# Split one-pass projections and a batchwise first normalisation in the prologue of a decoder layer

### What is the reference?

```python
x = x + attn(layernorm(x), Wq, bq, Wk, bk, Wv, bv, Wo, bo)       # causal, 16 heads
x = x + xattn(layernorm(x), ctx, mask)                           # 512 context tokens
x = x + ffn(layernorm(x), router, gate_up, down)                 # 16 experts, top 4

# in attn, with X the normalised tokens (2 x 256 x 256):
Q = (X @ Wq.T + bq).reshape(B, S, H, d_head) * scale
K = (X @ Wk.T + bk).reshape(B, S, H, d_head) * scale
V = (X @ Wv.T + bv).reshape(B, S, H, d_head)
```

### What does the change do?

The keys', queries' and values' weights and the turned tokens are split into high and low parts (fp32r), and each projection becomes the sum of three products. The split of the weights is shared by ScalarE and GpSimd; the turned tokens go to XH (ScalarE) and XL (VectorE) in place of xT. The statistics and reciprocal deviations are taken for one sequence after the other, and the number of warm matmuls goes from 14 to 10. The addition of the output bias moves behind the first low keys on GpSimd. On VectorE the second keys are taken ahead of the first low queries, and the first values behind the first mask. ScalarE starts the high queries after the first of their two halves. The numbers of three semaphore waits further back shift by one, and new semaphores are declared; the diff leaves these out.

```diff
--- before.py
+++ after.py
@@ -93,7 +93,7 @@
 
         xb = sb("xb", [P, NC, D])
         xn = sb("xn", [P, NC, D])
-        xT = sb("xT", [P, KD, T])
+        wqkv_high, wqkv_low = (sb(n, [P, 3, KD, D], F32R) for n in ("wqkv_high", "wqkv_low"))
         kT = sb("kT", [P, KD, T])
         qpar = sb("qpar", [P, KD, 2, T])
         vp = sb("vp", [P, NC, H, HP])
@@ -304,14 +305,28 @@
             def rstds(n):
 
                 chunks = slice((n - 1) % B * QC, (n - 1) % B * QC + QC)
-                pool.wait_ge(stat_done, n + 1)
+                pool.wait_ge(stat_done, n + 2)
                 g.tensor_tensor(rstd[:, chunks], ve[:, chunks], half[:, chunks], ALU.pow).then_inc(rstd_done, 1)
 
-            pool.wait_ge(row_in, 16)
-            for c in range(NC):
-                pool.wait_ge(x_in[c], 16)
-                i = g.tensor_tensor(xb[:, c, :], x[:, c, :], bo_b, ALU.add)
-            i.then_inc(xb_done, 1)
+            def add_output_bias():
+
+                pool.wait_ge(row_in, 16)
+                for c in range(NC):
+                    pool.wait_ge(x_in[c], 16)
+                    i = g.tensor_tensor(xb[:, c, :], x[:, c, :], bo_b, ALU.add)
+                i.then_inc(xb_done, 1)
+
+            def low_projection(j):
+
+                pool.wait_ge(wqkv_high_done[j], 1)
+                g.tensor_tensor(wqkv_low[:, j, :, :], wqkv[:, j, :, :], wqkv_high[:, j, :, :].bitcast(F32), ALU.subtract
+                                ).then_inc(wqkv_low_done[j], 1)
+
+            low_projection(1)
+            pool.wait_ge(qkv_in[0], 16)
+            g.tensor_copy(wqkv_high[:, 0, :, :], wqkv[:, 0, :, :]).then_inc(wqkv_high_done[0], 1)
+            low_projection(0)
+            low_projection(2)
 
 
             def low_gate_up(e, slot):
@@ -372,6 +387,7 @@
                 g.tensor_copy(WHd[e][:, :, :].rearrange("p k d -> p (k d)"), raw_w[e][:, :]).then_inc(whd_done, 1)
 
             low_keys(0)
+            add_output_bias()
             low_keys(1)
             high_gate_up(0)
             low_gate_up(0, 0)
@@ -414,12 +430,32 @@
             a.preload_act_table_set("natural_log_exp_and_others")
 
             act.wait_ge(eps_done, 1)
-            act.wait_ge(stat_done, 1)
-            a.activation(lnv[:, :], mv[:, :, 1], ACT.Ln, bias=eps[:, 0:1]).then_inc(ln_done, 1)
-            act.wait_ge(ln_done, 1)
-            a.activation(rstd[:, :], lnv[:, :], ACT.Exp, scale=-0.5).then_inc(rstd_done, 1)
-            act.wait_ge(lnT_done, 1)
-            a.activation(xT[:, :, 0:S], PS[:, 0, :].rearrange("p (k n) -> p k n", k=KD), ACT.Copy).then_inc(xT_done[0], 1)
+
+            def deviations(b):
+
+                cs = slice(b * QC, (b + 1) * QC)
+                act.wait_ge(stat_done, b + 1)
+                a.activation(lnv[:, cs], mv[:, cs, 1], ACT.Ln, bias=eps[:, 0:1]).then_inc(ln_done, 1)
+                act.wait_ge(ln_done, b + 1)
+                a.activation(rstd[:, cs], lnv[:, cs], ACT.Exp, scale=-0.5).then_inc(rstd_done, 1)
+
+            def high_turned(b):
+
+                act.wait_ge(lnT_done, b + 1)
+                a.activation(XH[:, :, b * S:(b + 1) * S], PS[:, b, :].rearrange("p (k n) -> p k n", k=KD), ACT.Copy
+                             ).then_inc(tH_done, 1)
+
+            def high_projection(j):
+
+                act.wait_ge(qkv_in[j], 16)
+                a.activation(wqkv_high[:, j, :, :], wqkv[:, j, :, :], ACT.Copy).then_inc(wqkv_high_done[j], 1)
+
+            deviations(0)
+            deviations(1)
+            high_projection(1)
+            high_turned(0)
+            high_turned(1)
+            high_projection(2)
 
 
             def high_gate_up(e, slot, pair):
@@ -439,8 +475,8 @@
                 a.activation(kh[m], kT[:, m, :], ACT.Copy).then_inc(kh_done, 1)
 
             def high_queries(m):
-                act.wait_ge(q_done, m + 1)
                 for r in range(2):
+                    act.wait_ge(q_done, 2 * m + r + 1)
                     i = a.activation(qh[m][:, r], q2[m][:, r], ACT.Copy)
                 i.then_inc(qh_done, 1)
 
@@ -616,16 +652,25 @@
                     v_.tensor_scalar(xn[:, c, :], src[:, c, :], mv[:, c, 0:1], rstd[:, c:c + 1], ALU.subtract, ALU.mult
                                      ).then_inc(xn_done, 1)
 
-            for c in range(NC):
-                dve.wait_ge(x_in[c], 16)
-                row_stats(x, c)
-            dve.wait_ge(bn_done, NC)
-            for c in range(NC):
-                i = v_.bn_aggr(mv[:, c, :], stats[:, c, :])
-            i.then_inc(stat_done, 1)
-            normalise(x, 0, range(NC))
-            dve.wait_ge(lnT_done, 2)
-            v_.tensor_copy(xT[:, :, S:T], PS[:, 1, :].rearrange("p (k n) -> p k n", k=KD)).then_inc(xT_done[1], 1)
+            for b in range(B):
+                for c in range(b * QC, (b + 1) * QC):
+                    dve.wait_ge(x_in[c], 16)
+                    row_stats(x, c)
+                dve.wait_ge(bn_done, (b + 1) * QC)
+                for c in range(b * QC, (b + 1) * QC):
+                    i = v_.bn_aggr(mv[:, c, :], stats[:, c, :])
+                i.then_inc(stat_done, 1)
+            for b in range(B):
+                normalise(x, b, range(b * QC, (b + 1) * QC))
+
+            def low_turned(b):
+
+                dve.wait_ge(tH_done, b + 1)
+                v_.tensor_tensor(XL[:, :, b * S:(b + 1) * S], PS[:, b, :].rearrange("p (k n) -> p k n", k=KD),
+                                 XH[:, :, b * S:(b + 1) * S].bitcast(F32), ALU.subtract).then_inc(tL_done, 1)
+
+            low_turned(0)
+            low_turned(1)
 
             def take_keys(m):
 
@@ -637,8 +682,8 @@
 
                 dve.wait_ge(q_ps, m + 1)
                 for r in range(2):
-                    i = v_.tensor_scalar(qpar[:, m, r, :], PS[:, Q_BANK[m], :], bq[:, m:m + 1], parity[:, r:r + 1], ALU.add, ALU.mult)
-                i.then_inc(q_done, 1)
+                    v_.tensor_scalar(qpar[:, m, r, :], PS[:, Q_BANK[m], :], bq[:, m:m + 1], parity[:, r:r + 1], ALU.add, ALU.mult
+                                     ).then_inc(q_done, 1)
 
             def low_queries(m):
 
@@ -652,9 +697,8 @@
             dve.wait_ge(param_in, 16)
             take_keys(0)
             take_queries(0)
+            take_keys(1)
             low_queries(0)
-            take_keys(1)
-            dve.wait_ge(row_in, 16)
 
             def take_values(b):
 
@@ -662,8 +706,6 @@
                     dve.wait_ge(v_ps, c // 2 * 2 + 2)
                     v_.tensor_tensor(vp[:, c, :, 0:DH], PS[:, 6 + c // 2, (c % 2) * D:(c % 2 + 1) * D].rearrange("p (h d) -> p h d", d=DH),
                                      bv_b.rearrange("p (h d) -> p h d", d=DH), ALU.add).then_inc(v_done, 1)
-
-            take_values(0)
 
             def outputs(b, qc, bank):
 
@@ -743,6 +785,9 @@
                                                         accum_out=nmax[:, v % 2, j, qc:qc + 1])
                         i.then_inc(max_done, 1)
 
+                if v == 0:
+                    dve.wait_ge(row_in, 16)
+                    take_values(0)
                 if v == NV - 1:
                     low_tokens(7, yh_done, 1, slice(0, S), yl_done)
                 if v == NV:
@@ -944,35 +989,57 @@
                 for _ in range(n):
                     t.matmul(PS[:, bank, :], warm[:, 0:P], warm[:, :], start=True, stop=True)
 
-            keep_warm(7, 14)
+            keep_warm(7, 10)
             pe.wait_ge(ident_done, 1)
             for b in range(B):
                 transposes(xn, b, b, xn_done, (b + 1) * QC)
 
             def project_heads(j, m, bank, done):
 
+                cols = slice(m * P, (m + 1) * P)
+                pe.wait_ge(wqkv_high_done[j], 1)
+                for k in range(KD):
+                    t.matmul(PS[:, bank, :], wqkv_high[:, j, k, cols], XH[:, k, :], start=(k == 0), stop=False)
+                for k in range(KD):
+                    t.matmul(PS[:, bank, :], wqkv_high[:, j, k, cols], XL[:, k, :], start=False, stop=False)
+                pe.wait_ge(wqkv_low_done[j], 1)
+                for k in range(KD):
+                    i = t.matmul(PS[:, bank, :], wqkv_low[:, j, k, cols], XH[:, k, :], start=False, stop=(k == KD - 1))
+                i.then_inc(done, 1)
+
+            def first_heads(j, m, bank, done):
+
+                cols = slice(m * P, (m + 1) * P)
+                pe.wait_ge(wqkv_high_done[j], 1)
                 for b in range(B):
-                    pe.wait_ge(xT_done[b], 1)
+                    tokens = slice(b * S, (b + 1) * S)
+                    pe.wait_ge(tH_done, b + 1)
                     for k in range(KD):
-                        i = t.matmul(PS[:, bank, b * S:(b + 1) * S], wqkv[:, j, k, m * P:(m + 1) * P], xT[:, k, b * S:(b + 1) * S],
-                                     start=(k == 0), stop=(k == KD - 1))
+                        t.matmul(PS[:, bank, tokens], wqkv_high[:, j, k, cols], XH[:, k, tokens], start=(k == 0), stop=False)
+                    pe.wait_ge(wqkv_low_done[j], 1)
```

(30 more changed lines are left out.)

### Where does the old version spend its time?

The page is one execution under the profiler, slowest core; times in us unless marked ns, Lnnn a source line. Parts: engine busy times, 40 slices in busy tenths (PEclk is TensorE's granted clock), DMA queues, the critical chain, the costliest instruction groups (busy, mean ns, idle before and its releaser), DMA issues.

```text
span 219.1 us, 4397 instructions
## 1 busy us (share of the span) xinstructions
PE 211.4 (96%) x1390; PEld 176.4 (80%) x1390; DVE 160.7 (73%) x440; ACT 129.6 (59%) x249; POOL 87.5 (40%) x77
## 2 busy tenths in 40 slices
PE   7999999999999899999999999999999999999995
PEld 2687766776787689799898898898898898898893
DVE  3469898869558657888998785785785786786754
ACT  2138789859641814468767765665676666666340
POOL 7249989304001110076347625615516516416000
DMA  6795530000000000004331342142141241310002
GB/s 208 297 377 170 145 100 0 0 3 1 3 0 0 0 3 1 0 2 148 144 84 66 140 144 81 63 144 63 80 144 41 102 144 24 120 48 0 0 0 97
DMA packets 8062, 17.45 MB, mean 80 GB/s; under 512 B 960, under 2 KB 3184, under 8 KB 7920
## 3 DMA queue, kind: packets, MB, share of 16 engines
q1 hardware_dynamic: 7616, 16.97, 23.0%
q10 hardware_dynamic: 432, 0.31, 0.5%
HBM read 16.75 MB, written 0.52 MB: 79 GB/s over the span
## 4 chain that ended last, share of the span: by engine, by line
PE 83%; DVE 8%; ACT 4%; issue 3%; POOL 1%; DVEq 0%; ACTq 0%; POOLq 0%
PE PS L1185 35%; PE PS L1201 20%; PE PS L957 3%; PE PS L1069 3%; PE PS L1054 3%; PE PS L945 3%; PE PS L1009 3%; ACT pr L458 2%; PE PS L1042 2%; PE PS L971 2%; PE PS L995 2%; PE PS L1230 2%; PE PS L1022 2%; PE PS L999 1%; DVE masked L741 1%
## 5 line engine op out<-in xcount | busy, mean ns | idle before, releaser
L320 POOL TENSOR_TENSOR WLg<-raw_g,WHg 128x1024 fp32r<-128x1024 f32 x16 | 38.4, 2399 | 69.3 <-ACT WHg L428 65.7
L1185 PE MATMUL PS<-XH,WHg 128*128 128x512 f32 x120 | 47.1, 392 | 0.0
L1185 PE MATMUL PS<-XL,WHg 128*128 128x512 f32 x120 | 46.9, 391 | 0.0
L1185 PE MATMUL PS<-XH,WLg 128*128 128x512 f32 x120 | 46.7, 389 | 0.0
L867 DVE TENSOR_SCALAR pt<-pt 128x512 f32<-128x512 f32 x30 | 23.8, 792 | 20.7 <-ACT pt L552 20.7
L1201 PE MATMUL PS<-WLd,HH 128*128 128x256 f32 x120 | 34.0, 283 | 0.0
L1201 PE MATMUL PS<-WHd,HL 128*128 128x256 f32 x120 | 33.9, 283 | 0.0
L1201 PE MATMUL PS<-WHd,HH 128*128 128x256 f32 x120 | 33.9, 282 | 0.0
L558 ACT ACTIVATE HH<-pt 128x512 fp32r<-128x512 f32 x30 | 18.9, 630 | 18.8 <-DVE pt L871 18.2
L552 ACT ACTIVATE pt<-PS,bup 128x512 f32<-128x512 f32 x30 | 20.6, 687 | 13.3 <-PE PS L1185 13.2
L871 DVE SCALAR_TENSOR_TENSOR pt<-pt 128x512 f32<-128x512 f32 x30 | 24.9, 830 | 4.2 <-DVE pt L867 1.4
(11 more groups left out here) (172 smaller groups left out, 358.5 us busy)
## 6 DMA issues: line engine op xcount, KB each, us to landing
raw_g<-we_d SPq DMA_DIRECT2D x16, 512.0 KB, 4.1
raw_w<-we_d SPq DMA_DIRECT2D x16, 256.0 KB, 2.7
ctxT<-ctxT_d SPq DMA_DIRECT2D x1, 1024.0 KB, 9.4
ctx_sb<-ctx_d SPq DMA_DIRECT2D x1, 1024.0 KB, 11.7
wqkv<-wqkv_d SPq DMA_DIRECT2D x3, 256.0 KB, 3.9
out_d<-x SPq DMA_DIRECT2D x4, 128.0 KB, 1.7
rows<-rows_d SPq DMA_DIRECT2D x1, 264.0 KB, 6.1
x<-x_d ACTq DMA_DIRECT2D x2, 128.0 KB, 2.8
```

The costliest lines, as they stand in the source:

```text
L320: g.tensor_tensor(WLg[slot][:, :, :, :].rearrange("p k g f -> p (k g f)"), raw_g[slot][:, :], WHg[slot][:, :, :, :].rearrange("p k g f -> ...
L1185: i = t.matmul(PS[:, 2 * m + part, :], w[slot][:, k, part, m * P:(m + 1) * P], xx[:, k, :], start=(n == 0), stop=(n == 3 * KD - 1))
```

### How fast was the old version?

| | |
|---|---|
| time, median of 3 (range) | 220.63 us (220.3 to 221.02) |
| the profiled execution's own time | 220.86 us |
| its span, first to last instruction | 219.1 us |
| busy PE / DVE / ACT / POOL | 211.4 / 160.7 / 129.6 / 87.5 us |
| granted TensorE clock | 1.00 |
| PE busy, tenths in 40 slices | `7999999999999899999999999999999999999995` |
| DVE busy, tenths in 40 slices | `3469898869558657888998785785785786786754` |

### What did the forecast say?

TensorE was taken to bound prologue and experts. 1.4 us to the first product plus 1.7 us of projections, less about 0.5 us idle, gave 2.6 us; later savings and values cancelled: 220.63 - 2.6 = 218.0 us, range 216.7 to 219.9.

### What happened to the run time?

New time over old: 0.9981, so close to no change.

The changed kernel takes 220.12 us (median of 18, 219.85 to 220.45), the kernel before 220.46 us (median of 18, 220.3 to 221.03): ratio 0.9981, 95% interval 0.9974 to 0.9987, a gain of 0.34 us where 2.6 us were forecast. The profiled execution took 219.93 us with a span of 218.2 us, granted clock 1.00; busy PE / DVE / ACT / POOL 209.2 / 161.0 / 132.1 / 92.4 us. TensorE has lost 2.2 us of busy time (211.4 to 209.2 us), and the time has fallen by 0.34 us.

A forecast was written before the change was run, and what follows sets the result against it.

The forecast's parts named there:

- the gain up to the first product: Prologue, start to first projection product: first product expected near 7.1 instead of 8.48 us, 1.4 us won.
- four warm matmuls less: Start of the kernel: dropping four warm matmuls frees TensorE by 4 x 0.42 = 1.7 us.
- The products: Projections: 512-column product 0.213 us, 256-column 0.122 us; 1.7 us saved ahead of the scores, 0.8 us behind.
- The first key projection: Ahead of the scores, done batchwise: 12 x 0.122 = 1.46 us instead of 1.81 us.
- The forecast that VectorE would hold the scores back: Before the scores: low queries on VectorE ready near 13 us, so TensorE idles about 0.5 us.
- Taking the values: First mask on VectorE: values (0.75 us) move into a full stretch, giving back about what the late products save.
- the cheaper products behind the scores: Projections after the first scores: cheaper products save 0.8 us more, about cancelled by taking the values later.
- What the prologue gives should reach the end: Whole kernel: the experts, the last stage, are TensorE-bound too, so the prologue's 2.6 us should reach the end.
- The rival of the forecast: Until the scores: TensorE stays at half rate, 5.5 us of products double, giving 223.5 us; chance of slower 0.08.

### Why was the prediction wrong?

The forecast was 2.6 us won in the prologue (1.4 us up to the first product, 1.2 us from there to the scores), nothing lost behind it, and so 218.0 us; the kernel went from 220.46 to 220.12 us. The main cause: the prologue wins 1.2 us instead of 2.6 us, and of this 0.8 us is given back at two places, 0.5 us at the last stores and 0.3 us in the score steps, where the new place of the values on VectorE costs 0.7 us. Of the 1.4 us that the prologue falls short, 0.5 us is a late start in the one trace that the forecast was made from. A second trace of each kernel puts the whole difference into stages (us):

| stage | before | after | measured | forecast |
|---|---|---|---|---|
| start to first product | 8.01 | 7.60 | -0.41 | -1.4 |
| first product to first scores | 7.07 | 6.29 | -0.78 | -1.2 |
| scores to last copy of turned probabilities | 42.03 | 42.32 | +0.29 | 0 |
| from there to the last accumulation's end | 159.37 | 159.38 | 0.0 | 0 |
| last accumulation to the end of the span | 2.12 | 2.61 | +0.49 | 0 |
| sum | 218.6 | 218.2 | -0.4 | -2.6 |

The medians differ by 0.34 us. The copies are the 15 of the turned (transposed) probabilities on VectorE.

**The step that failed first** is the gain up to the first product: "I expect the first product near 7.1 instead of 8.48 us: 1.4 us". It was 0.41 us. Half of the miss is in the kernel before: its profiled execution (220.86 us, median 220.46 us) had a late start. Its 14 warm matmuls ended at 7.27 us there and at 6.14 us in a second trace, so the usual first product comes nearer 8.0 than 8.48 us (a trace of 220.29 us had it at 8.01 us), and four warm matmuls less save no 1.7 us when the turns wait for the normalised chunks at 6.56 us anyway. The Trainium skill, "TensorE: Matmul & The Clock Gate", part 1 (the HAM clock gate), says that the point where TensorE goes from its lower to its higher rate varies by 500 ns either way from run to run. The two traces agree that it varies, but by more: the step is at some 4.7 us in one and after 6.5 us in the other. The other half is in the changed kernel: the input lands at 3.5 us, the first turn starts at 5.86 us, and the first turned tokens are there only at 6.83 us, with 0.6 us of copy behind them. Its ten warm matmuls all ran at 0.43 us (1.2 GHz) and ended at 5.83 us, and the first turn behind them still ran at this rate (timeline, kernel before first):

```profile
7.11 0.27 PE L929 MATMUL PS<-ident,xn 128*128 128x128 f32 x1
```

```profile
5.86 0.45 PE L974 MATMUL PS<-ident,xn 128*128 128x128 f32 x1
```

From the first turn to the first copy of turned tokens it took 1.0 us (0.9 us in the second trace) instead of 0.6 us (0.7 us in the second trace). The forecast had no term for this.

**The products** were priced by the chain's share over all 360 calls, 0.213 us; the chain holds fewer than 360, and where 24 stand in a row it has 5.47/24 = 0.228 us. That is small. The first key projection was priced 1.46 us and took 1.85 us, as its first pairs wait for the low weights (GpSimd ready at 7.87 us) and the low tokens (VectorE, 8.13 us). Together 0.78 us won instead of 1.2 us. The forecast that VectorE would hold the scores back held in kind, with 0.2 us instead of 0.5 us: TensorE waited so long for the low queries, behind 2.8 us of VectorE in one piece.

**Taking the values** behind the first mask was to cost about what the cheaper products behind the scores save, 0.8 us. The cost was there and about of this size; the saving was not. With only the values put back ahead of the first mask the kernel took 219.52 us, and the stage from the scores to the last copy shrank by 0.67 us, to 0.34 us less than in the kernel before. So of the 0.8 us of saving 0.34 us is seen, and the stage grew by 0.3 us.

**"What the prologue gives should reach the end"** held to 0.01 us over the 159 us up to the last accumulation, and failed behind it. The forecast had no term for the stores. An 8 KB packet of instructions, taken to be VectorE's since instructions added there move it, runs in the changed kernel at 215.5 us, among the four stores, and in the kernel before 1.3 us behind the last accumulation, when it disturbs nothing. The last store lands 0.5 us later (2.2 us after its issue instead of 1.7 us), and the kernel waits for it. That the packet holds up one DMA engine's share of the stores is read from the rate, 11 to 32 GB/s in a tail of 0.5 us; the trace does not number the engines. One VectorE instruction more in the kernel with only the batchwise normalisation and 10 warm matmuls moved the packet in among the stores and took the time from 219.93 to 220.39 us; thirteen more in the changed kernel moved it ahead of them and took the last landing back from 2.2 to 1.7 us. So this loss comes from where the code happens to lie, and not from the work that the change does. The Trainium skill, "Runtime: NRT & Kernel Launch", section "Instruction fetch mechanics", says that the sequencer fetches the next block over a DMA queue of its own while it runs the current one; the moved packet agrees, though the blocks on this queue are 8 KB and not the 16 KiB it names (the other instruction queue has those). The Trainium skill, "DMA: Bandwidth & Descriptors", section "Queues, rings and completion order", says that each DMA engine takes its queues in turn, a packet at a time; a tail at about a sixteenth of the full rate, as one engine kept busy by another queue would leave, agrees.

**The rival of the forecast**, TensorE at its lower rate until the scores (223.5 us), came for the first turns only: the products run 0.23 us per 256-column pair from 8.73 us on, the higher level (2.4 GHz). The range 216.7 to 219.9 us missed 220.12 us.

Of the whole change, the batchwise normalisation with 10 warm matmuls gives 0.64 us alone (219.93 us beside 220.57 us). The one-pass products, the splits and the new order win 0.6 us at the last accumulation (216.15 to 215.59 us) and lose 0.5 us again at the last store. What the new order of second keys and low queries costs by itself was not tried.

### What carries over to other kernels?

Compare a profiled execution's own time with the median before its waits are priced: here it was 0.4 us above, nearly all of it at the start, and the forecast took that for a gain. Look at the end as well as the place of the change: instructions added at the start of VectorE's program moved the last instruction packet in among the final stores or out of them, for 0.5 us at the end either way. When work is moved off the front of a chain, look at what the engine does in the gap first: VectorE stood idle just where the values had been.

### What did the runs show of the hardware?

- One instruction more on VectorE, a wait already met, cost 0.46 us: the 8 KB instruction packet came at 215.9 instead of 217.4 us, the longest store took 2.4 instead of 1.8 us and the last one 2.2 instead of 1.7 us.
- The rate of the warm matmuls doubled (0.43 us for 512 columns to half of it) at some 4.7 us in one execution of the same program and after 6.5 us in another, and the profile's granted clock showed 1.00 for both, also while they ran at the lower rate.
- Over the 159 us from the last copy of turned probabilities to the last accumulation, four traces of two kernels agree within 0.1 us; what these traces differ by lies before the first scores, in the first score steps and in the last store.
